# The last panel's narrow step in two parts, with plain products ahead of those times gamma

**Trace summary.** How to read it: one execution, slowest core, us unless ns; L and a number is a source line. 1 busy time by engine, 2 the same in 40 slices (tenths; PEclk the granted TensorE clock), 3 DMA queues, 4 the chain that set the end, 5 groups by cost and what they waited for, 6 DMA issues and landing times.

```text
span 377.8 us, 12541 instructions
## 1 busy us (share of the span) xinstructions
PE 369.3 (98%) x5802; PEld 219.4 (58%) x5802; DVE 282.5 (75%) x325; ACT 69.5 (18%) x177; POOL 55.3 (15%) x88
## 2 busy tenths in 40 slices
PE   8989999999999999999999999999999999999994
PEld 5645456664565466456645654664466456465883
DVE  6997989893699099639936990997299459979654
ACT  5620320500050005002300500050013004003111
POOL 5749400100010001001000100010010001001065
PEclk9999999999999999999999999999999999999999
DMA  8999999969895898789597958987796979930012
GB/s 254 350 346 353 387 386 386 383 224 388 286 387 185 306 359 311 258 281 391 197 378 279 388 178 334 344 324 244 278 392 209 363 283 386 386 143 3 3 61 83
DMA packets 60868, 108.40 MB, mean 287 GB/s; under 512 B 2544, under 2 KB 14064, under 8 KB 60816
## 3 DMA queue, kind: packets, MB, share of 16 engines
q1 hardware_dynamic: 60096, 107.36, 79.9%
q10 hardware_dynamic: 592, 0.18, 0.2%
q0 software_dynamic: 128, 0.07, 0.1%
HBM read 106.29 MB, written 1.31 MB: 285 GB/s over the span
## 4 chain that ended last, share of the span: by engine, by line
PE 92%; SPq 3%; DMA 3%; DVE 1%; ACT 0%; issue 0%
PE rest_sum L758 42%; PE wide_sum L792 33%; PE rest_sum L811 7%; DMA work<-adj_dram 3%; PE rest_sum L737 3%; SPq L240 3%; PE rest_sum L856 2%; PE wide_sum L845 2%; PE rest_sum L845 2%; PE wide_sum L811 1%; SPq L236 1%; PE rest_sum L777 0%; PE wide_sum L940 0%; PE rest_sum L913 0%; PE wide_sum L913 0%
## 5 line engine op out<-in xcount | busy, mean ns | idle before, releaser
L539 DVE STREAM_TRANSPOSE work<-work 128x1024 f32<-128x1024 f32 x200 | 227.4, 1205 | 73.3 <-PE rest_sum L758 71.3
L758 PE MATMUL rest_sum<-work,e 128*64 128x256 f32 x1440 | 157.6, 380 | 0.0
L758 PEld LDWEIGHTS rest_sum<-work,e 128*64 128x64 f32 x1440 | 102.5, 137 | 58.2 <-issue 7.7
L792 PE MATMUL wide_sum<-work,v_rep 32*64 32x512 f32 x2304 | 127.0, 588 | 0.0
L792 PEld LDWEIGHTS wide_sum<-work,v_rep 32*64 32x64 f32 x2304 | 51.2, 132 | 68.7 <-issue 65.9
L453 ACT COPY v_rep<-v_t 32x256 f32<-32x256 f32 x68 | 27.4, 403 | 210.2 <-DVE v_t L553 193.6
L351 POOL COPY v_rep<-v_t 32x256 f32<-32x256 f32 x36 | 14.4, 399 | 289.5 <-DVE v_t L553 260.6
L811 PE MATMUL rest_sum<-work,v_rep 32*64 32x256 f32 x896 | 26.0, 377 | 0.0
L811 PEld LDWEIGHTS rest_sum<-work,v_rep 32*64 32x64 f32 x896 | 20.0, 131 | 5.4 <-DVE work L539 2.3
L737 PE MATMUL rest_sum<-work,e 128*64 128x256 f32 x160 | 19.1, 385 | 0.9 <-DMA work<-adj_dram 0.7
L737 PEld LDWEIGHTS rest_sum<-work,e 128*64 128x64 f32 x160 | 10.7, 136 | 8.1 <-DMA work<-adj_dram 1.4
(11 more groups left out here) (94 smaller groups left out, 145.6 us busy)
## 6 DMA issues: line engine op xcount, KB each, us to landing
work<-adj_dram SPq DMA_DIRECT2D x90, 1024.0 KB, 11.2
work<-adj_dram SPq DMA_DIRECT2D x20, 512.0 KB, 9.0
xr<-x_dram SPq DMA_DIRECT2D x5, 256.0 KB, 4.1
out_dram<-xr SPq DMA_DIRECT2D x9, 128.0 KB, 1.8
out_dram<-xr ACTq DMA_DIRECT2D x1, 128.0 KB, 1.8
gamma<-L_gnn_ln_gamma_dram POOLq DMA_DIRECT2D x1, 32.0 KB, 5.6
beta<-L_gnn_ln_beta_dram POOLq DMA_DIRECT2D x1, 32.0 KB, 5.6
w_two<-L_gnn_W_u_dram ACTq DMA_DIRECT2D x1, 16.0 KB, 3.2
```

The costliest lines, as they stand in the source:

```text
L539: nc.vector.transpose(pair, pair).then_inc(pair_turned, 1)
L758: last = nc.tensor.matmul(part[D * h:D * h + D], e[:, t, :], work[:, p % 2, t, W // 2 * h:W // 2 * h + W // 2], start=t in (0, 2 * split), ...
L792: last = nc.tensor.matmul(h_sum[g][D * h:D * h + D, 0:WIDE * SQ].rearrange("d (b t r) -> d b t r", b=2, r=SQ), block_of(p, g, j), wide_row ...
```

**Old kernel.**

| | before |
|---|---|
| median of 3 runs | 380.3 us (379.7 to 380.5) |
| profiled execution, its own time | 379.62 us |
| its span, first to last instruction | 377.8 us |
| granted TensorE clock, mean | 0.998 |
| TensorE matmul busy | 369.3 us (98%) |
| TensorE weight load busy | 219.4 us (58%) |
| VectorE busy | 282.5 us (75%) |
| ScalarE busy | 69.5 us (18%) |

**Task.**

```python
h = jnp.maximum(_layernorm(x), 0.0)                 # eps 1e-5, no gamma
u = par_u[0] * par_u[1] * (diag_u[:, None] * h[:2048] @ W_u) + h[:2048]
i = par_i[0] * par_i[1] * (diag_i[:, None] * h[2048:] @ W_i) + h[2048:]
e = jnp.concatenate([u, i])
h2 = adj @ (adj.T @ e)
mu, var = jnp.mean(h2, -1), jnp.var(h2, -1)
out = x + (h2 - mu) * rsqrt(var + 1e-5) * ln_gamma + ln_beta + h
```

**Change tried.**

`rest_step` for the last panel is issued as two calls of four tiles: the first into `early`, the second into `late`, from the second half of their columns, once the scaling of the wide tiles has read those banks. Behind the first call `take_last` adds `early` to all eight tiles, in two operations of four tiles; for the last four these are the sums of the panel before. Behind the second call it adds `late` to the last four, two tiles at a time. The products with `fold` are split: the plain ones of all eight tiles are issued first, into `spare`, then those times gamma into `v_sum`. ScalarE does both squares ahead of both roots, and VectorE both sums ahead of the reciprocals.

```diff
-        last_bank = [late[2], late[3]]
+        plain_bank = [spare[0], spare[1]]
+        gamma_bank = [v_sum[0], v_sum[1]]
...
             for half in range(2):
-                act.wait_ge(fin_flipped, TAIL + half + 1)
-                nc.scalar.activation(fin_square[:, TAIL, :].rearrange("p (b k d) -> p b k d", b=2, d=D)[:, half],
-                                     last_bank[half][:].rearrange("p (k a d) -> p k a d", a=2, d=D)[:, :, 0],
-                                     ACT.Square).then_inc(fin_squared, 1)
+                act.wait_ge(last_plain, half + 1)
+                nc.scalar.activation(fin_square[:, TAIL, :].rearrange("p (b c) -> p b c", b=2)[:, half],
+                                     plain_bank[half][:, 0:NARROW // 2 * D], ACT.Square).then_inc(fin_squared, 1)
+            for half in range(2):
                 act.wait_ge(fin_var, TAIL + half + 1)
...
-            def take_last(q):
-                dve.wait_ge(last_done, 3)
-                first, end = 2 * q, 2 * q + 2
+            def take_last(part, first, end):
+                dve.wait_ge(last_done, 3 + part)
+                banks = wide_sum if part else rest_sum
                 rows = h_acc[:, WIDE + first:WIDE + end, :, :].rearrange("p t g r -> p g t r")
-                sums = rest_sum[:, :, SQ * first:SQ * end].rearrange("p g (t r) -> p g t r", r=SQ)
+                sums = banks[:, :, SQ * first:SQ * end].rearrange("p g (t r) -> p g t r", r=SQ)
...
-            for q in range(4):
-                take_last(q)
+            take_last(0, 0, NARROW // 2)
+            take_last(0, NARROW // 2, NARROW)
+            dve.wait_ge(last_taken, 2)
+            take_last(1, NARROW // 2, NARROW // 2 + 2)
+            take_last(1, NARROW // 2 + 2, NARROW)
...
             def last_scale(half):
                 dve.wait_ge(fin_rstd, TAIL + half + 1)
+                dve.wait_ge(last_gamma, half + 1)
...
-                                        last_bank[half][:].rearrange("p (k a d) -> p k a d", a=2, d=D)[:, :, 1],
+                                        gamma_bank[half][:, 0:NARROW // 2 * D].rearrange("p (k d) -> p k d", d=D),
...
             last_sum(0)
+            last_sum(1)
             last_inverse(0)
-            last_sum(1)
...
-            def rest_step(p, blocks):
+            def rest_step(p, blocks, first, count, banks, close):
...
-                                early[g][D * h:D * h + D, 0:NARROW * SQ].rearrange("d (t r) -> d t r", r=SQ),
-                                block_of(p, g, j), rows_of(p, 2 * WIDE, NARROW, g, j),
-                                start=p < last_p and k == 0, stop=p == last_p and k == BLOCKS // 2 - 1)
+                                banks[g][D * h:D * h + D, SQ * first:SQ * (first + count)].rearrange("d (t r) -> d t r", r=SQ),
+                                block_of(p, g, j), rows_of(p, 2 * WIDE + first, count, g, j),
+                                start=k == 0 and (p < last_p or first > 0), stop=close and k == BLOCKS // 2 - 1)
...
-            rest_step(last_p, range(BLOCKS // 2)).then_inc(last_done, 1)
+            rest_step(last_p, range(BLOCKS // 2), 0, NARROW // 2, early, True).then_inc(last_done, 1)
+            pe.wait_ge(fin_scaled, 4)
+            rest_step(last_p, range(BLOCKS // 2), NARROW // 2, NARROW // 2, late, True).then_inc(last_done, 1)
+
+            def last_product(half, k, a, bank):
+                first = D * (k % 4)
+                return nc.tensor.matmul(bank[half][:, first:first + D], h_acc[:, WIDE + k].rearrange("p g r -> p (g r)"),
+                                        fold[:, a, :], start=True, stop=True)
+
             pe.wait_ge(gamma_ready, 1)
-            for q in range(4):
-                pe.wait_ge(last_taken, q + 1)
-                for k in range(2 * q, 2 * q + 2):
-                    first = P * (k % 4)
-                    last = nc.tensor.matmul(last_bank[q // 2][:, first:first + P],
-                                            h_acc[:, WIDE + k].rearrange("p g r -> p (g r)"),
-                                            fold[:].rearrange("p a d -> p (a d)"), start=True, stop=True)
-                if q % 2 == 1:
-                    last.then_inc(fin_flipped, 1)
+            pe.wait_ge(last_taken, 2)
+            for k in range(4):
+                last = last_product(0, k, 0, plain_bank)
+            last.then_inc(last_plain, 1)
+            for k in range(4, 8):
+                if k % 2 == 0:
+                    pe.wait_ge(last_taken, 3 + (k - 4) // 2)
+                last = last_product(1, k, 0, plain_bank)
+            last.then_inc(last_plain, 1)
+            for half in range(2):
+                for k in range(4 * half, 4 * half + 4):
+                    last = last_product(half, k, 1, gamma_bank)
+                last.then_inc(last_gamma, 1)
```

More of the change, by code:

```diff
@@ L177, in build @@
         fin_squared = sem("fin_squared")
+        last_plain = sem("last_plain")
+        last_gamma = sem("last_gamma")
         fin_var = sem("fin_var")
@@ L927, in _ @@
             pe.wait_ge(fin_scaled, 2)
-            rest_step(last_p - 1, range(4))
+            rest_step(last_p - 1, range(4), 0, NARROW, early, False)
             pe.wait_ge(h_taken, 4)
@@ L931, in _ @@
             flip_group(3)
-            rest_step(last_p - 1, range(4, BLOCKS // 2))
+            rest_step(last_p - 1, range(4, BLOCKS // 2), 0, NARROW, early, False)
             pe.wait_ge(pair_turned, PAIRS * PANELS)
-            rest_step(last_p, range(BLOCKS // 2)).then_inc(last_done, 1)
-            pe.wait_ge(gamma_ready, 1)
-            for q in range(4):
-                pe.wait_ge(last_taken, q + 1)
-                for k in range(2 * q, 2 * q + 2):
-                    first = P * (k % 4)
-                    last = nc.tensor.matmul(last_bank[q // 2][:, first:first + P],
-                                            h_acc[:, WIDE + k].rearrange("p g r -> p (g r)"),
-                                            fold[:].rearrange("p a d -> p (a d)"), start=True, stop=True)
-                if q % 2 == 1:
-                    last.then_inc(fin_flipped, 1)
+            rest_step(last_p, range(BLOCKS // 2), 0, NARROW // 2, early, True).then_inc(last_done, 1)
[5 more added lines that the diff above has]
+                                        fold[:, a, :], start=True, stop=True)
+            pe.wait_ge(gamma_ready, 1)
+            pe.wait_ge(last_taken, 2)
[11 more added lines that the diff above has]
+                last.then_inc(last_gamma, 1)
 INPUTS = ['x', 'adj', 'L0_gnn_W_u', 'L0_gnn_diag_u', 'L0_gnn_par_u', 'L0_gnn_W_i', 'L0_gnn_diag_i', 'L0_gnn_par_i',
```

**Predicted.** The prediction took the gapless chain of waits in the last microseconds, from TensorE's narrow step to the final add, as the bound. Saving 0.75 us and costing 0.55 gave about -0.2 us: 380.2 us, range 379.4 to 382.6.

**Outcome.** About level: a run takes 0.32% more time than it did.

The changed kernel takes 381.68 us (median of 9 runs, 380.8 to 382.27) against 380.3 us before: the ratio is 1.0032, 95% interval 1.0023 to 1.0041, so it is slower by 0.9 to 1.6 us.

A forecast was written before the change was run, and what follows sets the result against it.

The forecast's parts named there:

- 131/8 is 16.4 ns, so 4.2 us, 0.55 more than today: Last panel's narrow step: 131 ns weight loads, eight tiles in flight, set the pace of 256 instructions; costs 0.55 us.
- way to slower: Narrow step paced by loading or issuing, not columns: 28.4 ns gives 383.2 us, 20 ns 381.1; slower overall had 0.38.
- The saving behind the step: From step's end to last add: early adds overlap, plain products start at once; 5.10 us becomes about 4.35, saving 0.75.
- the gamma products hide behind the squares: Behind the last narrow step: products times gamma run during the two squares of 0.39 us, adding no time.

**Why the prediction was right or wrong.**

The forecast was no change worth the name, 380.2 us, with 0.42 for within 0.2% and 0.38 for slower. It was slower: 381.68 us against 380.3 before. That lies inside the range of 379.4 to 382.6, but on the other side of the kernel before than the forecast.

**The main cause is the supply of TensorE's instructions.** The split doubles the step's instructions and halves the time of each, and TensorE runs out of program in the second part: a hole of 0.95 us, where the whole stretch from the start of the step to the last add lost 1.01 us. With the split alone undone the loss was gone (ratio 1.0006, 0.9995 to 1.0017). With the overlapped adds put behind the step the hole stayed, 1.29 us long, at the same instruction, with VectorE idle. With 64 more instructions ahead in the program it moved by exactly 32 matrix instructions, each of which has a load beside it, and a second one opened 128 further on. With the step cut in four parts there were three holes, one of them with every other compute engine idle, and 392.16 us. Each of these seven holes ended 2.35 to 2.8 us after a packet of the instruction queue had begun. So the program comes in blocks of 128 matrix instructions and their 128 loads. A block of 256-column instructions lasts 128 x 28.4 ns = 3.63 us, and there was no hole; a block of 128-column ones lasts about 2.05 us, and there was.

The Trainium skill, in "Runtime: NRT & Kernel Launch", section "Instruction fetch mechanics", says that instructions are fetched in 16 KiB blocks of 256, the next while the current one runs. The runs agree on the block: 16.4 KB a packet, and 256 instructions from hole to hole. The same section of the Trainium skill calls the cost of crossing a block mostly hidden; here it was 0.68 to 2.67 us behind blocks that lasted 1.6 to 2.64 us.

**The step that failed: "131/8 is 16.4 ns, so 4.2 us, 0.55 more than today".** This priced the step of 256 matrix instructions: it asked what the columns and the weight loads (131 ns each, eight at a time) allow and took the larger; for the supply of the instructions it had no term. The step cost 1.40 us more in place of 0.55: 0.95 of hole and 0.45 of pace. For what the sum counted it was nearly exact: without the hole, and without the 64 instructions of the panel before at 28.4 ns each, the two parts took 5.90 - 64 x 0.0284 = 4.08 us, 15.9 ns for each instruction. With the hole it is 5.03 us, 19.6 ns. The prediction's way to slower, an even pace set by "loading or issuing", gave 381.1 us at 20 ns. That this comes so near is luck: the instructions kept a pace of 15.9 ns, and TensorE then stood still for want of the next ones.

**The saving behind the step was mis-sized: 0.75 us forecast, 0.39 measured.** The plain products (those without gamma, which the squares need) did start at once, and the adds did overlap (with the split undone and the rest kept, it took 5.35 us from the end of the step to the last add, in place of 4.71). But "the gamma products hide behind the squares" was wrong. There are 32 product instructions now where there were 16, and their weight loads alone fill 3.65 us, so the last one is done 3.73 us behind the step, and the last scaling waits 0.39 us for it. This wait makes up the 0.36 us that the saving fell short. The prediction had the rate, 0.116 us a load, and used it for the plain half only.

Had the hole been absent, the step's 0.45 us and the saving would give 0.45 - 0.39 = +0.06 us: no change, as forecast. That is arithmetic on the trace; no kernel with the split and without a hole was run.

**What to carry to other kernels.**

Before matmuls are cut narrower, count instructions as well as columns: here a block of 128 float32 matrix instructions with their loads that lasted 2.64 us or less left TensorE waiting for program text, and one that lasted 3.63 us did not (where between them the limit lies was not measured). A hole under "issue" that stays when the neighbours' work is moved, and that shifts with the number of instructions ahead of it, is such a wait. And when a fused product is cut in two, price the second set of weight loads to its end, up to who waits for its last result.

**What was not expected of the hardware.**

- Behind a hole the next packet of the instruction queue began 0.95 to 1.85 us after TensorE resumed, and its block was in use 2.4 to 2.7 us later: from the first instruction of a block to that of the next went 3.63 us with 64 more instructions ahead, and 4.28 and 3.46 us with four parts. The kernel before, with 3.63 us for a block of its narrow step, stood close to the edge by these numbers.
- 128 redundant waits added 64 instructions to the trace, not 128.
- With the adds behind the whole step, TensorE's granted clock fell from 1.00 (2.4 GHz) to 0.50 (1.2 GHz) behind pauses of 1.29 and 1.48 us, and the products behind them took 6.35 us where the changed kernel had 3.73. That was one execution of 384.85 us; another kept a mean clock of 1.000 and took 382.55. The kernel with 64 instructions more kept 1.00 in its profiled execution, behind pauses of 0.68 and 0.99 us, but four of its six executions had a mean of only 0.989 to 0.994. With four parts all four had 0.976 to 0.978; with the change alone, and its one hole of 0.95 us, none of nine was under 0.997. So kernels with more holes lose more than the holes' length in some executions; why not in all is open.
